# One gathered tile in 56 of a graph layer is fetched by 128 single-row copies from SyncE and ScalarE

## Chip, cores and metric

The kernel runs on one core of one Trainium2 chip. The metric is the device time of one execution in microseconds (us); a comparison uses the median of several runs. The engines are TensorE (PE), VectorE (DVE), ScalarE (ACT), GpSimd (POOL) and SyncE (SP). Each has its own list of instructions and they meet at semaphores.

## What is computed

A layer of a graph network over N = 6250 nodes and E = 106250 edges, D = 96 features, float32. The edges are sorted by their target `dst`.

```python
h = jnp.maximum(_layernorm(x, axis=-1), 0.0)
msg = jax.nn.relu(h[src] + edge_attr)
aggr = jax.ops.segment_sum(msg, dst, num_segments=x.shape[0])
y = h + aggr
y = jax.nn.relu(y @ W1 + b1) @ W2 + b2
out = x + h + jax.nn.relu(y)
```

The costly part is `h[src]`: 106250 rows of 384 bytes from places that the data gives.

## The kernel before

**Groups.** The edges are worked through in 104 groups of 1024, eight tiles of 128 edges (`EG` = 8). Groups go round through four slots (`NS` = 4, slot s = g mod 4), so a *round* is four groups; there are 25 rounds and a last one of four groups. Each slot has one buffer each for the row numbers (`idx`), the gathered rows (`hsrc`), the edge features (`msg`) and the selection matrices (`pick`).

**Two ways to fetch rows.** h is first computed, stored to HBM as `h_rows` and kept in SBUF as a three-part bf16 `table`. Of a group's eight tiles, seven (`PG` = 7) are fetched by GpSimd, one indirect DMA of 128 rows each (`gather`, L429). The eighth is fetched by TensorE: VectorE builds 0/1 matrices (`choose`, L750) from a broadcast list of row numbers (`src_all`), TensorE multiplies them with the table (49 products, L1014), and VectorE adds the three parts into the last tile of `hsrc` (L761).

**One group, engine by engine.**
- SyncE (`load_group`): waits until group g-4 is summed (`summed`), issues the number list `idx` (L303) and the broadcast list (L309), waits until group g-4 is multiplied (`multiplied`), issues the edge features in two transfers (L315, L316). Once a round it stores a finished block of the output (L334).
- GpSimd: waits for `idx`, issues seven gathers.
- VectorE: makes `choose` for group g+1, adds the parts of group g, waits for the gathers, sums `msg += hsrc` (L784), then adds the window of group g-1 to `sums` (L798).
- ScalarE: relu of `msg` (L532), then the `pick` matrices of the next group (L523, L527); once a round the first layer's relu of a finished block (L584).
- TensorE: fetches the eighth tile of group g+1 (L1014), then multiplies `msg` with `pick` (L986), and once a round the two small layers.

All loops are hardware loops, one body of a round; the loop counter lives in a register, so addresses in a loop are computed in registers. Outside the loops addresses are constants. The order on each engine is the order of the code; no scheduler moves it.

**Around the start.** While the first two rounds run, SyncE stores h (L357); after round 1 VectorE forms x + h in `xk`, and SyncE writes it to HBM and reads it back in another layout (L363 to L366), between the loads of groups 11 and 12.

Of the kernel before, what the change touches and what calls it, by code (L numbers as in the profile page):

```python
# [21 lines left out]
I32 = mybir.dt.int32  # L22
# [6 lines left out]
def gnn_kernel(nc, x, src, dst, edge_attr, W1, b1, W2, b2, out):  # L29
# [23 lines left out]
    FG = 6  # L53
    NX = 3
    late = [-(-(FG - s) // NS) for s in range(NS)]
    assert NS < FG <= FR * NS
# [11 lines left out]
    LAG = 3  # L68
    EARLY = ROUNDS - LAG
    AJ = 8  # L70
    assert NM + P == P * (-(-N // P))
# [28 lines left out]
    with ExitStack() as ctx:  # L100
# [79 lines left out]
        hsrc = [sb(f"hsrc{s}", [P, EG * D]) for s in range(NS)]  # L180
        msg = [sb(f"msg{s}", [P, EG * D]) for s in range(NS)]

        t_hsrc = sb("t_hsrc", [TE, D])
# [44 lines left out]
        h_copied = sem("h_copied")  # L228
        idx_in = sems("idx_in")
        idx_last = sems("idx_last")  # L230
# [12 lines left out]
        multiplied = sems("multiplied")  # L243
        added = sems("added")
        wave_hi = sem("wave_hi")
        wave_rest = sem("wave_rest")
# [42 lines left out]
        def landed(s, rnd):  # L289
# [3 lines left out]
            return 16 * late[s] + 16 * PG * (rnd + 1)  # L293

        block = ctx.enter_context(nc.Block())


        @block.sync
        def _(sp):
            def load_idx(g, s, rnd):  # L300
                if rnd is not FIRST:
                    sp.wait_ge(summed[s], rnd)
                sp.dma_start(idx[s][:, 0:PG], src_main[:, bass.ds(g, 1), :]).then_inc(idx_in[s], 16)  # L303
                if isinstance(g, int) and g < FG:
                    sp.dma_start(idx[s][:, PG:EG], src_last[:, g, :]).then_inc(idx_last[s], 16)
# [12 lines left out]
            def load_part(s, rnd):  # L318

                sp.wait_ge(summed[s], rnd)  # L320
                sp.dma_start(idx[s][:, 0:RT], src_part).then_inc(idx_in[s], 16)
# [4 lines left out]
            def load_group(g, s, rnd):  # L326
                load_idx(g, s, rnd)
# [12 lines left out]
            for s in range(2):  # L340
                load_idx(s, s, FIRST)
            sp.dma_start(xk[0:WHOLE, 0:TA * D], x_rows[0:WHOLE, 0:TA * D]).then_inc(half_in[0], 16)
            sp.dma_start(xk[WHOLE:P - 1, 0:TA * D], x_rows[WHOLE:P - 1, 0:TA * D]).then_inc(half_in[0], 16)
            sp.dma_start(xk[P - 1:P, 0:TA * D], x_end[:, 0:TA * D]).then_inc(half_in[0], 16)
            for s in range(2, NS):
                load_idx(s, s, FIRST)
            for s in range(NS):
# [10 lines left out]

            for g in range(NS, (FR + 1) * NS):
                load_group(g, g % NS, g // NS)  # L360

            sp.wait_ge(xh_done, 1)
            sp.dma_start(xh_table, xk[:, :]).then_inc(xh_stored, 16)  # L363
            sp.wait_ge(xh_stored, 16)
            sp.dma_start(xm, xh_main).then_inc(xh_in, 16)
            sp.dma_start(xt[0:NT, :], xh_rows[NM:N, :]).then_inc(xh_in, 16)  # L366
            with sp.Fori(FR + 1, LAG + 1) as i:
                for s in range(NS):
                    load_group(i * NS + s, s, i)

            with sp.Fori(LAG + 1, ROUNDS) as i:
                for s in range(NS):
                    load_group(i * NS + s, s, i)
                store_block(i - (LAG + 1), i - LAG)
            for s in range(PEELED - 1):
                load_group(ROUNDS * NS + s, s, ROUNDS)
            load_part(PEELED - 1, ROUNDS)
# [35 lines left out]
        def _(pool):  # L413
# [21 lines left out]

            for s in range(NX):
                pool.wait_ge(idx_in[s], 16)
                pool.wait_ge(idx_last[s], 16)
                for j in range(EG):
                    nc.gpsimd.indirect_dma_start(  # L440
                        out=hsrc[s][:, j * D:(j + 1) * D], out_offset=None, in_=x,
                        in_offset=bass.IndirectOffsetOnAxis(ap=idx[s][:, j:j + 1], axis=0),
                    ).then_inc(gathered[s], 16)
            pool.wait_ge(h_stored, 32)
            pool.wait_ge(tail_in, 32)
            for g in range(NX, FR * NS):
                s, rnd = g % NS, g // NS
                pool.wait_ge(idx_in[s], 16 * (rnd + 1))
# [8 lines left out]
            with pool.Fori(16 * (FR + 1), 16 * (ROUNDS + 1), 16) as arrived:  # L457
                for s in range(NS):
                    pool.wait_ge(h_stored, 32)
                    pool.wait_ge(idx_in[s], arrived)  # L460
                    gather(idx[s], hsrc[s], gathered[s], range(PG))
            for s in range(PEELED):
                pool.wait_ge(idx_in[s], 16 * (ROUNDS + 1))
                if s < PEELED - 1:
                    gather(idx[s], hsrc[s], gathered[s], range(PG))
# [19 lines left out]
        def _(act):  # L485
# [101 lines left out]
            for s in range(NS):  # L587
                relu(s, 1)
            with act.Fori(FR, LAG) as i:
                for s in range(NS):  # L590
                    relu(s, i)
            act.wait_ge(weights_in, 64)
            with act.Fori(LAG, ROUNDS) as i:
                for s in range(FB + 1):
                    relu(s, i)
                layer1(0, i - (LAG - 1))
                for s in range(FB + 1, NS):
                    relu(s, i)
            for s in range(PEELED - 1):
# [31 lines left out]
        def _(dve):  # L631
# [121 lines left out]

            def group(g, s, rnd, last=False):

                fetches = not last and (not isinstance(g, int) or g >= FG)
                if not last and (not isinstance(g, int) or FG <= g + 1 < NF):
                    choose_rows(g + 1, (s + 1) % NS, rnd + (s + 1) // NS)
                if fetches:
                    dve.wait_ge(fetched[1], g - (FG - 1))  # L760
                    nc.vector.tensor_reduce(hsrc[s][:, PG * D:EG * D],  # L761
                                            row_ps[s % 2][:, 0:PARTS * D].rearrange("p (c d) -> p d c", c=PARTS),
                                            AX.X, ALU.add).then_inc(rows_summed, 1)
                    dve.wait_ge(rows_summed, g - (FG - 1))
                dve.wait_ge(attr_in[s], 32 * (rnd + 1))
                if isinstance(g, int) and g < NX:
                    row_moments(s)
                    dve.wait_ge(e_scaled[s], 1)
                    nc.vector.scalar_tensor_tensor(msg[s][:, :], hsrc[s][:, :], 0.0, msg[s][:, :], ALU.max, ALU.add  # L769
                                                   ).then_inc(summed[s], 1)  # L770
                elif last:
                    for n, (j0, j1) in enumerate(last_steps):
                        if n:
                            add_window(g - 1, s - 1, rnd)
                            dve.wait_ge(last_gathered, 16 * (RT - j0))
                        else:
                            dve.wait_ge(gathered[s], landed(s, rnd - 1) + 16 * j1)
                        part = slice(j0 * D, j1 * D)
                        nc.vector.tensor_tensor(msg[s][:, part], msg[s][:, part], hsrc[s][:, part], ALU.add
                                                ).then_inc(summed[s], 1)  # L780
                    return
                else:
                    dve.wait_ge(gathered[s], landed(s, rnd))
                    nc.vector.tensor_tensor(msg[s][:, :], msg[s][:, :], hsrc[s][:, :], ALU.add).then_inc(summed[s], 1)  # L784
                if rnd is not FIRST or s > 0:
# [70 lines left out]
            dve.wait_ge(chosen[1], FR * NS - FG)  # L856
            with dve.Fori(FR, LAG) as i:
                for s in range(NS):
                    group(i * NS + s, s, i)

            dve.wait_ge(xh_in, 32)
            dve.wait_ge(h_stored, 32)
            with dve.Fori(LAG, ROUNDS) as i:
                for s in range(NS):
                    group(i * NS + s, s, i)
                finish_block(i - LAG, 0, i - (LAG - 1))
            for s in range(PEELED):
# [280 lines left out]
```

## Time and profile before

| | |
|---|---|
| median of 3 runs | 963.78 us (962.38 to 966.0) |
| the profiled execution | 965.0 us, its span 963.0 us |
| PE busy | 817.5 us, 85% of the span |
| POOL busy | 722.2 us, 75% |
| DVE busy | 604.0 us, 63% |
| ACT busy | 420.8 us, 44% |
| TensorE's mean granted clock | 0.953 of full speed |
| HBM traffic | 100 GB/s over the span |

The profile comes from one execution; its rows count from the start of the span. An engine's busy time leaves out register instructions and the time in which it issues DMAs; GpSimd's gathers are shown with a duration of their own, and what lies between two of them is shown as idle time with the word "issue". SPq and ACTq are DMA issues of SyncE and ScalarE: the time that the engine spends to hand over one transfer, not the transfer.

### The profile page before, as it was taken

What the parts mean: (1) busy time and instruction counts of PE and PEld (TensorE: products, weight loads), DVE (VectorE), ACT (ScalarE), POOL (GpSimd) and SP (SyncE); (2) the same over time, 40 slices, a digit from 0 to 9 for tenths busy, and PEclk for the clock granted to TensorE, in tenths of its full rate; (3) what the DMA queues carried; (4) which work ended last, traced back from release to release, by engine and by line L of the source; (5) the groups of instructions that cost most, each with busy time, mean ns of one, the idle gap of its engine ahead of it and who ended that gap; (6) DMA issues with size and microseconds to landing.
All of it is one profiled execution on the core that took longest, in us unless ns stands there. A gap on an engine that the chain in (4) does not pass through costs nothing.

```text
span 963.0 us, 19738 instructions
## 1 busy us (share of the span) xinstructions
PE 817.5 (85%) x6623; PEld 651.5 (68%) x6623; DVE 604.0 (63%) x883; ACT 420.8 (44%) x1108; POOL 722.2 (75%) x744
## 2 busy tenths in 40 slices
PE   0256989889989999889899999889989998999984
PEld 0135777767767777767777777767767776777773
DVE  6865856666666566656666665665675666656651
ACT  3885433443443344334434443443444344434432
POOL 6887877777777777777777777777777777777773
PEclk9966999999999999999999999999999999999995
DMA  8423574433433443343333333433433343343321
GB/s 214 133 65 94 182 199 99 99 80 97 101 83 96 101 101 84 95 100 96 82 101 98 94 90 94 101 84 93 101 84 94 100 101 87 92 101 100 85 69 33
DMA packets 91574, 96.38 MB, mean 100 GB/s; under 512 B 47084, under 2 KB 65902, under 8 KB 90917
## 3 DMA queue, kind: packets, MB, share of 16 engines
q1 hardware_dynamic: 67470, 58.48, 22.2%
q0 software_dynamic: 23488, 36.08, 17.1%
q10 hardware_dynamic: 598, 1.60, 0.7%
q8 instruction: 9, 0.15, 0.1%
q14 instruction: 9, 0.07, 0.0%
HBM read 88.87 MB, written 7.22 MB: 100 GB/s over the span
## 4 chain that ended last, share of the span: by engine, by line
POOL 68%; issue 24%; ACT 1%; PE 1%; DVE 1%; POOLq 1%; DMA 0%; SPq 0%; DVEq 0%
POOL hsrc L429 68%; ACT pick L523 0%; ACT sums L557 0%; POOLq L457 0%; DMA hsrc<-h_rows,idx 0%; PE tr_ps L997 0%; DMA idx<-src 0%; PE tr_ps L1033 0%; POOLq L100 0%; ACT pick L527 0%; DVE e_stats L726 0%; PE win_ps L986 0%; POOLq L460 0%; DVE msg L769 0%; DVE hsrc L667 0%
## 5 line engine op out<-in xcount | busy, mean ns | idle before, releaser
L429 POOL DMA_INDIRECT hsrc<-h_rows,idx x709 | 693.3, 978 | 216.1 <-issue 215.8
L1014 PE MATMUL row_ps<-table,choose 128*128 128x288 bf16 x4753 | 613.5, 290 | 26.1 <-DVE choose L750 25.8
L1014 PEld LDWEIGHTS row_ps<-table,choose 128*128 128x128 bf16 x4753 | 465.1, 99 | 157.3 <-DVE choose L750 26.8
L750 DVE TENSOR_TENSOR choose<-col_ids,const_ps 128x3200 bf16<-128x3200 bf16 x194 | 338.9, 1785 | 12.1 <-PE row_ps L1014 6.7
L532 ACT ACTIVATE msg<-msg 128x768 f32<-128x768 f32 x103 | 86.8, 843 | 506.3 <-DVE msg L784 505.1
L784 DVE TENSOR_TENSOR msg<-msg,hsrc 128x768 f32<-128x768 f32 x100 | 96.8, 968 | 290.1 <-DMA hsrc<-h_rows,idx 290.0
L986 PE MATMUL win_ps<-pick,msg 128*96 128x80 f32 x1660 | 169.6, 258 | 66.7 <-ACT msg L532 63.5
L523 ACT ACTIVATE pick<-node_id,less_rel 128x80 f32<-128x80 f32 x830 | 219.0, 346 | 0.0
L986 PEld LDWEIGHTS win_ps<-pick,msg 128*96 128x96 f32 x1660 | 158.1, 172 | 89.3 <-issue 85.8
L527 ACT ACTIVATE pick<-pick 128x640 f32<-128x640 f32 x104 | 76.5, 736 | 3.3
L761 DVE TENSOR_REDUCE hsrc<-row_ps 128x96 f32<-128x288 f32 x97 | 43.7, 451 | 0.0
L440 POOL DMA_INDIRECT hsrc<-x,idx x24 | 26.6, 1109 | 11.2 <-issue 7.0
L742 DVE TENSOR_SCALAR src_off<-src_all,row 128x128 bf16<-128x128 int32 x97 | 28.8, 297 | 3.7 <-issue 3.7
L798 DVE TENSOR_TENSOR sums<-sums,win_ps 96x80 f32 x104 | 24.1, 232 | 6.9 <-ACT sums L557 3.6
L745 DVE COPY const_ps<-src_off 128x64 int32<-128x64 int32 x97 | 22.1, 228 | 3.3
L1033 PE MATMUL tr_ps<-sums,w 96*96 (+1 forms) x48 | 17.0, 440 | 4.0 <-DVE sums L798 3.4
L997 PE MATMUL tr_ps<-ident,hk 128*96 128x128 f32 x49 | 11.0, 379 | 10.6 <-ACT sums L557 10.6
L997 PEld LDWEIGHTS tr_ps<-ident,hk 128*96 128x96 f32 x49 | 7.2, 172 | 14.1 <-issue 13.8
L974 PE MATMUL y_ps<-ident,tail_rel 1*10 1x1 f32 x1 | 0.2, 167 | 17.5 <-DVE tail_rel L704 17.5
L968 PE MATMUL tr_ps<-ident,rel_row 104*128 104x104 f32 x8 | 1.6, 386 | 15.1 <-DVE span L676 15.1
L840 DVE SCALAR_TENSOR_TENSOR hk<-y_ps,xk 128x192 f32 (+1 forms) x23 | 8.2, 358 | 9.6 <-PE y_ps L1040 9.5
L1040 PE MATMUL y_ps<-w2b,act 97*128 97x96 f32 x92 | 13.9, 275 | 0.0
(101 smaller groups left out, 146.4 us busy)
## 6 DMA issues: line engine op xcount, KB each, us to landing
msg<-edge_attr SPq DMA_DIRECT2D x103, 336.0 KB
hsrc<-h_rows,idx POOLq DMA_INDIRECT x709, 2.5
src_all<-src SPq DMA_DIRECT2D x97, 64.0 KB, 3.0
msg<-edge_attr SPq DMA_DIRECT2D x103, 48.0 KB
xh_rows<-xk SPq DMA_DIRECT2D x1, 2352.0 KB
xk<-xh_rows SPq DMA_DIRECT2D x1, 2304.0 KB
out<-hk SPq DMA_DIRECT2D x24, 96.0 KB
idx<-src SPq DMA_DIRECT2D x103, 3.5 KB
```

The source lines that it names most:

```text
L429: nc.gpsimd.indirect_dma_start(out=hsrc_s[:, j * D:(j + 1) * D], out_offset=None, in_=h_rows, in_offset=bass.IndirectOffsetOnAxis(ap=idx_s ...
L440: nc.gpsimd.indirect_dma_start(out=hsrc[s][:, j * D:(j + 1) * D], out_offset=None, in_=x, in_offset=bass.IndirectOffsetOnAxis(ap=idx[s][:, ...
L523: last = nc.scalar.activation(pick[s][:, j, :], node_id[:, :], ACT.Abs, bias=less_rel[:, bass.ds(g, 1), j])
L527: nc.scalar.activation(pick[s][:, 0:tiles, :], pick[s][:, 0:tiles, :], ACT.Relu, bias=1.0, scale=-1.0).then_inc(picked[s], 1)
L532: nc.scalar.activation(msg[s][:, :], msg[s][:, :], ACT.Relu).then_inc(relu_done[s], 1)
L742: nc.vector.tensor_scalar(src_off[:, :], src_all[s][:, :], row0[:, 0:1], None, ALU.subtract).then_inc(src_off_ready, 1)
L750: nc.vector.tensor_tensor(choose[:, k0:k1, :], col_ids[:, k0:k1, :], src_ps.unsqueeze(1).broadcast_to([P, k1 - k0, P]), ALU.is_equal).then ...
L761: nc.vector.tensor_reduce(hsrc[s][:, PG * D:EG * D], row_ps[s % 2][:, 0:PARTS * D].rearrange("p (c d) -> p d c", c=PARTS), AX.X, ALU.add). ...
L784: nc.vector.tensor_tensor(msg[s][:, :], msg[s][:, :], hsrc[s][:, :], ALU.add).then_inc(summed[s], 1)
L798: nc.vector.tensor_tensor(sums[:, bass.ds(first, WIN)], sums[:, bass.ds(first, WIN)], win_ps[s % 2][0:D, 0:WIN], ALU.add).then_inc(added[s ...
L986: last = nc.tensor.matmul(win_ps[s % 2][0:D, 0:WIN], msg[s][:, j * D:(j + 1) * D], pick[s][:, j, :], start=(j == 0), stop=(j == tiles - 1))
L1014: last = nc.tensor.matmul(row_ps[s % 2][:, 0:PARTS * D], choose[:, k, :], table[:, k, :, :].rearrange("p c d -> p (c d)"), start=(k == 0), ...
```

## The change

Two rounds, an even and an odd one, now form a loop body, a *pair* q = 2, 4, ..., 22 (`PAIRED` = 24); q = 2 is written out, the other ten are a loop. The last group of a pair, 4q+7 in slot 3 (`RS`), is gathered into a buffer of its own, `hsrc_rows`, and GpSimd gathers only six of its seven tiles. The seventh is copied row by row: SyncE copies 80 rows, ScalarE 48. Each loads the row numbers as a list (`ix_sp`, `ix_act`), reads eight at a time into registers, and issues eight copies of 384 bytes. The batches of eight lie between the other work as `SP_BATCHES` and `ACT_BATCHES` say: SyncE 2, 1, 2, 1, 2, 1, 1, 0 behind the loads of groups 4q+3 to 4q+10, ScalarE one behind each of the first six relu and pick steps of the pair. VectorE waits for `sp_rows_in` and `act_rows_in` before the sum of group 4q+7. With q = 2 the move of x + h comes behind SyncE's first two batches. `idx_in` is split into an even and an odd semaphore for each slot. Rounds 24 and 25 are as before and stand outside the loop.

```diff
+    RS = NS - 1
+    BR = 8
+    SP_ROWS = 80
+    ACT_ROWS = P - SP_ROWS
+    SP_BATCHES = (2, 1, 2, 1, 2, 1, 1, 0)
+    ACT_BATCHES = (1, 1, 1, 1, 1, 1, 0, 0)
...
+        def row_numbers(ix, r0, engine):
+
+            at = ix[0:1, :].rearrange("o (r j) -> o j r", j=PG)[:, PG - 1, r0:r0 + BR]
+            return nc.values_load_multi_w_load_instructions(at, engines=(engine,), min_val=0, max_val=N - 1)[1]
...
+            def load_group(g, s, rnd, odd, listed=None):
+                load_idx(g, s, rnd, odd)
                 if not isinstance(g, int) or g >= FG:
                     load_src_all(g, s)
+                if listed is not None:
+                    sp.wait_ge(ix_sp_in, listed)
                 load_attr(g, s, rnd)
...
+            def copy_rows(n):
+
+                for b in range(sum(SP_BATCHES[:n]), sum(SP_BATCHES[:n + 1])):
+                    for r, row in enumerate(row_numbers(ix_sp, b * BR, mybir.EngineType.SP)):
+                        p = b * BR + r
+                        sp.dma_start(hsrc_rows[p:p + 1, (PG - 1) * D:PG * D], h_rows[bass.ds(row, 1), :]
+                                     ).then_inc(sp_rows_in, 16)
...
+            def load_pair(q):
+
+                sp.dma_start(ix_sp[:, :], src_groups[bass.ds(q * NS + (NS + RS), 1), 0:SP_ROWS * PG]
+                             ).then_inc(ix_sp_in, 16)
+                load_group(q * NS + RS, RS, q, 0, q * 8)
+                copy_rows(0)
+                if q is FR:
+                    move_xh()
                 for s in range(NS):
+                    load_group(q * NS + (NS + s), s, q + 1, 1)
+                    copy_rows(1 + s)
+                if q is not FR:
+                    store_block(q - LAG, q - (LAG - 1))
+                for s in range(RS):
+                    load_group(q * NS + (2 * NS + s), s, q + 2, 0)
+                    copy_rows(1 + NS + s)
+                store_block(q - (LAG - 1), q - (LAG - 2))
...
+                for s in range(NS):
+                    pool.wait_ge(h_stored, 32)
+                    pool.wait_ge(idx_odd[s], arrived)
+                    if s == RS:
+                        gather(idx[s], hsrc_rows, gathered[s], range(PG - 1))
+                    else:
+                        gather(idx[s], hsrc[s], gathered[s], range(PG))
...
+            def relu_pair(q):
+
+                act.dma_start(ix_act[:, :], src_groups[bass.ds(q * NS + (NS + RS), 1), SP_ROWS * PG:GPE]
+                              ).then_inc(ix_act_in, 16)
+                act.wait_ge(ix_act_in, q * 8)
                 for s in range(NS):
+                    relu(s, q)
+                    copy_rows(s)
+                    if s == FB and q is not FR:
+                        layer1(0, q - (LAG - 1))
+                for s in range(NS):
+                    relu(s, q + 1)
+                    copy_rows(NS + s)
+                    if s == FB:
+                        layer1(0, q - (LAG - 2))
...
+                    if by_copy:
+                        dve.wait_ge(sp_rows_in, pair * (8 * SP_ROWS))
+                        dve.wait_ge(act_rows_in, pair * (8 * ACT_ROWS))
```

On SyncE, in the loop before, this stands between the edge features of slot 2 and those of slot 3 (L303 the number list, L309 the broadcast list, L315 and L316 the edge features; ISA is a register instruction):

```order
L316 DMA msg<-edge_attr 128x96
L303 ISA [waits summed3]
L303 DMA idx<-src 128x7
L309 ISA
L309 DMA src_all<-src 128x128
L315 ISA [waits multiplied3]
L315 DMA msg<-edge_attr 128x672
```

In the pair's loop body the same place, ahead of slot 3's second load, has one batch between them (L322 is the read of eight numbers with its checks, L398 the copies):

```order
L345 DMA msg<-edge_attr 128x96
L322 TENSOR_LOAD ix_sp
L322 ISA x16
L398 ISA
L398 DMA hsrc_rows<-h_rows 1x96
...
L398 ISA
L398 DMA hsrc_rows<-h_rows 1x96
L332 DMA idx<-src 128x7 [waits summed3]
L338 ISA
L338 DMA src_all<-src 128x128
L344 ISA [waits multiplied3]
L344 DMA msg<-edge_attr 128x672
```

The load of slot 3 has moved behind one register load, 24 register instructions and eight one-row copies (of which two are shown). Elsewhere in the pair there are two batches or none at such a place.

On ScalarE, in the loop before, a relu follows the picks of its group at once (L523 and L527 picks, L532 relu):

```order
L523 ACTIVATE pick<-node_id,less_rel 128x80
L527 ACTIVATE pick<-pick 128x640 [waits apart1]
L532 ACTIVATE msg<-msg 128x768 [waits summed1]
L523 ISA [waits multiplied2]
```

In the pair's loop body the relu of slot 1 (L599) has a batch ahead of it:

```order
L594 ACTIVATE pick<-pick 128x640 [waits apart1]
L322 TENSOR_LOAD ix_act
L322 ISA x16
L661 ISA
L661 DMA hsrc_rows<-h_rows 1x96
...
L661 ISA
L661 DMA hsrc_rows<-h_rows 1x96
L599 ACTIVATE msg<-msg 128x768 [waits summed1]
L590 ISA [waits multiplied2]
```

The relu of six groups in eight stands behind such a batch.

## Rows read from the trace of the kernel before

**Rows 1.** The page: the chain that ended last, and GpSimd's gathers.
```profile
POOL 68%; issue 24%; ACT 1%; PE 1%; DVE 1%; POOLq 1%; DMA 0%; SPq 0%; DVEq 0%
...
L429 POOL DMA_INDIRECT hsrc<-h_rows,idx x709 | 693.3, 978 | 216.1 <-issue 215.8
```

**Rows 2.** The waits, whole span: who waited for whom; total, times, longest.
```profile
ACT msg L532 <- DVE msg L784: 505.1, 100, 8.2
DVE msg L784 <- DMA hsrc<-h_rows,idx: 290.0, 94, 7.2
POOL hsrc L429 <- issue: 215.8, 708, 0.3
...
POOL hsrc L429 <- DMA idx<-src: 0.3, 1, 0.3
```

**Rows 3.** The windows view: each engine's busy time, granted clock, DMA share.
```profile
core 0: us, PE busy (x) PEld busy (x) DVE busy (x) ACT busy (x) POOL busy (x), PEclk, DMA share, GB/s
...
500.00:900.00 400.00, 367.87 (x3026) 292.43 (x3024) 252.32 (x328) 165.85 (x461) 303.30 (x318) 0.98 0.39 95
```

**Rows 4.** The timeline of one group, about 504 us: start, duration, engine, line.
```profile
503.84 0.99 DVE L784 TENSOR_TENSOR msg<-msg,hsrc 128x768 f32<-128x768 f32 x1 [2.11 <-DMA hsrc<-h_rows,idx]
...
505.01 0.33 SPq L303 DMA_DIRECT2D idx<-src  x1
...
505.53 0.33 SPq L309 DMA_DIRECT2D src_all<-src  x1
...
505.85 1.55 PE L986 MATMUL win_ps<-pick,msg 128*96 128x80 f32 x16
...
507.58 0.33 SPq L315 DMA_DIRECT2D msg<-edge_attr  x1
...
508.09 0.33 SPq L316 DMA_DIRECT2D msg<-edge_attr  x1
```

**Rows 5.** The same view: SyncE, an edge issue and the store behind it.
```profile
181.56 0.33 SPq L316 DMA_DIRECT2D msg<-edge_attr  x1
182.20 0.37 SPq L334 DMA_DIRECT2D out<-hk  x1
```

**Rows 6.** The same view: SyncE's issues of one partition, at the start.
```profile
3.94 0.23 SPq L344 DMA_DIRECT2D xk<-x  x1
...
15.66 0.28 SPq L352 DMA_DIRECT2D w2b<-L_gnn_b  x1
15.98 0.31 SPq L353 DMA_DIRECT2D b1c<-L_gnn_b  x1
```

**Rows 7.** The same view: SyncE around its two register reads near the end.
```profile
922.21 0.80 SPq L324 DMA_DIRECT2D msg<-edge_attr  x2
924.43 34.94 SPq L334 DMA_DIRECT2D out<-hk  x3
```

**Rows 8.** The same view: SyncE from the xh store to the loads behind it.
```profile
112.16 0.43 SPq L363 DMA_DIRECT2D xh_rows<-xk  x1
...
126.67 2.23 SPq L303 DMA_DIRECT2D idx<-src  x1
...
129.89 1.26 SPq L316 DMA_DIRECT2D msg<-edge_attr  x1
131.20 0.43 SPq L303 DMA_DIRECT2D idx<-src  x1
131.67 0.43 SPq L309 DMA_DIRECT2D src_all<-src  x1
```

**Rows 9.** The DMA view: one queue's packets, bytes, share; one issue's size, landing.
```profile
q0 software_dynamic: 23488, 36.08, 17.1%
...
src_all<-src SPq DMA_DIRECT2D x97, 64.0 KB, 3.0
```

**Rows 10.** The timeline: first and last of GpSimd's last 41 gathers.
```profile
899.79 0.94 POOL L429 DMA_INDIRECT hsrc<-h_rows,idx  x1 [0.30 <-issue]
...
949.72 0.94 POOL L429 DMA_INDIRECT hsrc<-h_rows,idx  x1 [0.30 <-issue]
```

More of the change, by code:

```diff
@@ L54, in gnn_kernel @@
     NX = 3
+    RS = NS - 1
[4 more added lines that the diff above has]
+    ACT_BATCHES = (1, 1, 1, 1, 1, 1, 0, 0)
+    assert sum(SP_BATCHES) * BR == SP_ROWS and sum(ACT_BATCHES) * BR == ACT_ROWS
     late = [-(-(FG - s) // NS) for s in range(NS)]
@@ L69, in gnn_kernel @@
     EARLY = ROUNDS - LAG
+    PAIRED = ROUNDS - 1
+    assert LAG == FR + 1 and FR == 2 and PAIRED % 2 == 0 and PEELED == NS
     AJ = 8
@@ L244, in gnn_kernel @@
         added = sems("added")
+        ix_sp_in = sem("ix_sp_in")
+        ix_act_in = sem("ix_act_in")
+        sp_rows_in = sem("sp_rows_in")
+        act_rows_in = sem("act_rows_in")
         wave_hi = sem("wave_hi")
@@ L293, in landed, with landed_in_pair @@
             return 16 * late[s] + 16 * PG * (rnd + 1)
+        def landed_in_pair(s, q, odd):
+            before = 16 * late[s] + 16 * PG * FR + (2 * PG - (s == RS)) * 8 * (q - FR)
+            return before + 16 * PG + (16 * (PG - (s == RS)) if odd else 0)
+        def row_numbers(ix, r0, engine):
+            at = ix[0:1, :].rearrange("o (r j) -> o j r", j=PG)[:, PG - 1, r0:r0 + BR]
+            return nc.values_load_multi_w_load_instructions(at, engines=(engine,), min_val=0, max_val=N - 1)[1]
         block = ctx.enter_context(nc.Block())
@@ L371, in _ @@
[L371 to L374, printed above, removed]
+            for g in range(NS, FR * NS + RS):
+                load_group(g, g % NS, g // NS, g // NS % 2)
+            def copy_rows(n):
[4 more added lines that the diff above has]
+                                     ).then_inc(sp_rows_in, 16)
@@ L752, in choose_rows, with group @@
                         src_ps.unsqueeze(1).broadcast_to([P, k1 - k0, P]), ALU.is_equal).then_inc(chosen[b], 1)
-            def group(g, s, rnd, last=False):
+            def group(g, s, rnd, last=False, pair=None, odd=False):
+                by_copy = pair is not None and odd and s == RS
+                rows = hsrc_rows if by_copy else hsrc[s]
                 fetches = not last and (not isinstance(g, int) or g >= FG)
@@ L782, in group @@
                 else:
-                    dve.wait_ge(gathered[s], landed(s, rnd))
-                    nc.vector.tensor_tensor(msg[s][:, :], msg[s][:, :], hsrc[s][:, :], ALU.add).then_inc(summed[s], 1)
+                    if by_copy:
+                        dve.wait_ge(sp_rows_in, pair * (8 * SP_ROWS))
+                        dve.wait_ge(act_rows_in, pair * (8 * ACT_ROWS))
+                    if isinstance(rnd, int) and rnd < FR:
+                        dve.wait_ge(gathered[s], landed(s, rnd))
+                    elif pair is None:
+                        dve.wait_ge(gathered[s], landed_in_pair(s, PAIRED, rnd == ROUNDS))
+                    else:
+                        dve.wait_ge(gathered[s], landed_in_pair(s, pair, odd))
+                    nc.vector.tensor_tensor(msg[s][:, :], msg[s][:, :], rows[:, :], ALU.add).then_inc(summed[s], 1)
                 if rnd is not FIRST or s > 0:
@@ L856, in _, with group_pair @@
             dve.wait_ge(chosen[1], FR * NS - FG)
-            with dve.Fori(FR, LAG) as i:
+            def group_pair(q):
                 for s in range(NS):
[L859 to L863, printed above, removed]
-                for s in range(NS):
-                    group(i * NS + s, s, i)
-                finish_block(i - LAG, 0, i - (LAG - 1))
+                    group(q * NS + s, s, q, pair=q)
+                if q is FR:
+                    dve.wait_ge(xh_in, 32)
+                    dve.wait_ge(h_stored, 32)
+                else:
+                    finish_block(q - LAG, 0, q - (LAG - 1))
+                for s in range(NS):
+                    group(q * NS + (NS + s), s, q + 1, pair=q, odd=True)
+                finish_block(q - (LAG - 1), 0, q - (LAG - 2))
+            group_pair(FR)
+            with dve.Fori(FR + 2, PAIRED, 2) as q:
+                group_pair(q)
+            for s in range(NS):
+                group(PAIRED * NS + s, s, PAIRED)
+            finish_block(PAIRED - LAG, 0, PAIRED - (LAG - 1))
             for s in range(PEELED):
```

80 lines of the change are left out of this document (47 added, 33 removed).

## The prediction

> **What bounds the kernel now.** I read the page's busy times and its chain first. GpSimd and its own issue time make up 92% of the chain that ended last, TensorE 1% [rows 1]. The waits say the same from the other side: GpSimd's 709 row gathers [rows 1] are almost always held by their own issue, 0.3 us each, and once, for 0.3 us, by a list of numbers [rows 2]. VectorE waits 290.0 us for gathers to land, ScalarE 505.1 us for VectorE, 100 times, 5.05 us each [rows 2]. In the stretch from 500 to 900 us 318 gathers take 400 us, 1.258 us each [rows 3]. A group has seven, so 8.8 us. TensorE is busy 367.87 of those 400 us, 8.1 us a group [rows 3]: it could follow a period of 8.1 us and no shorter. So the time is the number of GpSimd's gathers times about 1.26 us, plus what stands before and behind.
>
> **SyncE's budget now.** SyncE is a helper with slack, and the change spends it, so I counted it in its issue rows [rows 4]. VectorE's sum ends at 504.83 (503.84 and 0.99); the number list is issued at 505.01, 0.18 later; list and broadcast list end at 505.86; then SyncE waits for the window product, which ends at 507.40, and issues two edge transfers from 507.58 to 508.42. Without waits that is 0.18 + 0.85 + 0.18 + 0.84 = 2.05 us a group. A store with its lead runs from 181.89 to 182.57, 0.68 us [rows 5]. SyncE runs about three groups ahead of GpSimd's need: the list of group g+4 goes out when group g is summed.
>
> **What the change removes.** Eleven pairs of rounds (q = 2, 4, ..., 22), each with one gather less in 56. 11 x 1.258 = 13.8 us off GpSimd, if nothing else ends later. The span would be 963.0 - 13.8 = 949.2. The period of eight groups falls from 70.4 to 55 x 1.258 = 69.2, 8.65 a group, above TensorE's 8.1.
>
> **What it adds on SyncE, for each eight groups:** ten batches of (one register load of eight numbers, sixteen register instructions, eight copies with a register instruction each).
>
> - One copy. The trace of before has single-partition issues: 0.23 us, and 0.28 with 0.04 behind it to the next [rows 6]. I take 0.26 (the middle). Where the address comes from a register the gap is not 0.04 but 0.19: 505.34 to 505.53 [rows 4]. So 0.26 + 0.19 = 0.45 us, eight are 3.6. Bounds: 0.23 + 0.04 = 0.27 (register work hidden) and 0.33 + 0.19 = 0.52, the full-size issue [rows 4]; 2.2 to 4.2.
> - One batch read. Nothing of before reads eight numbers at once. The nearest rows: SyncE's last two edge issues end at 923.01, then it reads and checks two single flags, and the store issues at 924.43 [rows 7]. 1.42 less a gap of 0.04 is 0.69 for one read with its check. A further number costs at least nothing and at most a whole 0.69, so a batch's read is between 0.69 and 5.5. I take the part that a register step costs in the loop, 0.19 - 0.04 = 0.15, for each of the seven further numbers: 0.69 + 1.05 = 1.74, nearer the low end, since one load fetches all eight.
> - So a batch is b = 5.34 us (bounds 2.9 and 9.7; by the nearest rows between 5.0 and 6.0: copies at 0.42 to 0.47, reads at 1.6 to 2.3), and ten are 53.4.
>
> SyncE's other work in those eight groups: 8 x 2.05 = 16.4; two stores 1.4; the list of row numbers 0.5; the wait for it, 3.0 us from issue to landing as for the broadcast list [rows 9], of which 1.6 passes in issuing list, list and broadcast list: 1.4; loop 0.2. Sum 19.9. **With the copies 73.3 us, against 69.2 that GpSimd needs.** SyncE's waits for sums and products vanish when it runs late, so it becomes the bound. The point at which that happens is b = (69.2 - 19.9) / 10 = 4.93 us.
>
> **The sum.** SyncE issues the xh store at 112.16 [rows 8]; before that the change only adds the list. Then 2 batches, 10.7, to 122.9. The xh transfers and the next group's four issues took from 112.16 to 131.15 [rows 8], 19.0: to 141.9. Eight more batches 42.7, six unrolled loads of four issues 0.47 apart [rows 8], 11.4, one store 0.4: to 196.4. Ten pairs in the loop, 733: to 929.4. The last list of the loop (group 98) is issued 2.7 before that (2.05 and 0.68) and lands 3.0 later, 929.7. Before, the last 41 gathers, those of groups 98 to 103, began from 899.79 to 949.72, 1.248 us apart [rows 10]; GpSimd alone would now be there at 886.0. They take 41 x 1.248 = 51.2: to 980.9, and 12.3 follow the last one (949.72 + 0.94 to 963.0) [rows 10]: span 993.2. The profiled execution's own time is 965.0, 2.0 over its span, and the median of the runs is 1.2 below it: 993.2 + 2.0 - 1.2 = **994 us**. As a rule: 950 plus 110 us for each microsecond that b exceeds 4.94.
>
> Who then waits: GpSimd for the number lists, and VectorE, once in eight groups, for the rows. Behind VectorE's wait for the rows (group 4q+7) stand its sum, the window addition and the choose matrices of two groups on, so ScalarE and TensorE follow; SyncE itself then needs that sum for the next load of slot 3. The last batch is out 3.2 us before SyncE reaches that wait (a load, a store, the row-number list); its rows land in 3.0, and the sum takes 1.0: about 1 us a pair, while the list is in flight anyway, so it lies in the 1.4 taken for that.
>
> **ScalarE.** Six batches in eight groups, 32.0 us, and a wait of about 2 for its list, against 8 x 5.05 = 40.4 us of waiting for VectorE [rows 2]. It fits; in the six groups it runs 0.3 us over each, so its relu comes up to 1.7 late, which TensorE's 0.5 us a group in hand and the two free groups take back. Cost nothing; if its b were over 6.4 it would be the bound instead.
>
> **The transfers.** A gather packet costs 17.1% of 16 engines over 963 us for 23488 packets, 0.112 us [rows 9]. 128 more, even all on one of the 16 engines, are 14.3 us in 70: that engine goes from a share of 0.39 [rows 3] to 0.59. Hidden. The Trainium skill ("DMA: Bandwidth & Descriptors", Why a DMA increments its semaphore by 16 and not by 1) says that a one-partition copy does run on one engine; no row here shows it.
>
> **Rivals.**
>
> *GpSimd stays the bound; faster (0.30).* If b is under 4.94, SyncE keeps its lead and the 13.8 us come through: 963.8 - 13.8 = 950 us. For it: copies at 0.23 + 0.19 = 0.42 and checks cheaper than 0.15 give 3.4 + 1.4 = 4.8, and the lag of the first pair (about 15 us by the xh transfers) is inside SyncE's lead of three groups. Against it: both terms must be at their low ends. From b = 4.94 on it fails; this is the other side of my forecast. The Trainium skill ("DMA: Bandwidth & Descriptors", Issuing engines are not separate DMA queues) calls the sequencer's time to initiate a DMA usually small beside the DMA itself; by that rule this rival would hold, and the time would be 950. The rows make it 0.45 us of issue for a copy of 384 bytes, repeated 80 times.
>
> *A near draw (0.10).* b between 5.03 and 5.12: gain and stall cancel, 959 to 968 us.
>
> *The forecast (0.50).* b from 5.12 to 6.0: 969 to 1066 us, likeliest 994.
>
> *The eight numbers cost as eight reads, or the copies queue (0.10).* A read of 0.69 for each number makes b = 3.6 + 5.5 = 9.1, so 950 + 110 x 4.2 = 1408 us. Or copies that land one after another, 3.0 us each: 80 x 3.0 = 240 us for a pair, some 2,700 us for eleven. Against the second: list and broadcast list are issued 0.52 apart and the latter still lands in 3.0 [rows 4, 9]. Against the first: the step of 0.15. Between 1066 and these lies the rest of the tail.
>
> **The numbers.** Predicted 994 us, the likeliest case. The range must reach to the GpSimd-bound case, which alone has 0.30, so it starts at 947, and ends at 1066 (b = 6.0): 0.13 is left out, most of it above. The likeliest case's own range is 969 to 1066. A measurement of this kernel tells about 0.5%, 5 us, from no change: faster than 959 has 0.30, within 0.10, slower than 968.6 has 0.60.
>
> **What would show it.** In the profile after: GpSimd with 698 gathers still at 1.25 us each, but waiting for the number lists, 40 us or so in all; SyncE's waits for sums and products nearly gone inside the loop; one-row issues spaced 0.45 us; 5.3 us from a batch's first issue back to the end of the issue before it; pairs repeating every 73 us. VectorE's sum of every eighth group held by the copied rows. Wrong if GpSimd still waits for nothing but its own issue (then b is under 4.94, and the time 950), if ScalarE's relu is what TensorE waits for in most groups, or if the spacing of the copies grows beyond 0.5 us, which would be a queue and not an issue cost.

## The result: 1251.7 us, 30% slower, with SyncE as the bound

The changed kernel takes 1251.7 us (median of 4 runs, 1250.5 to 1252.1) against 963.1 us for the kernel before on the same chip. The ratio is 1.300, 95% interval 1.296 to 1.304. Its profiled span is 1248.4 us. The forecast was 994 us, at most 1066.

The page of the changed kernel, for the chain that ended last and for three groups of instructions:

```profile
SPq 60%; issue 22%; PE 7%; ACT 3%; DVE 2%; DMA 2%; DVEq 1%
SPq L322 28%; SPq L398 21%; PE row_ps L1124 5%; SPq L332 3%; SPq L345 2%; SPq L344 2%; SPq L338 2%; PE win_ps L1096 2%; DMA hsrc_rows<-h_rows 1%; ACT pick L590 1%; SPq L365 1%; DMA xh_rows<-xk 1%; ACT sums L624 1%; ACT msg L599 0%; DVE msg L884 0%
...
L486 POOL DMA_INDIRECT hsrc<-h_rows,idx x632 | 630.8, 998 | 476.1 <-DMA idx<-src 295.5
...
L832 DVE TENSOR_SCALAR src_off<-src_all,row 128x128 bf16<-128x128 int32 x97 | 29.6, 305 | 309.3 <-DMA src_all<-src 307.9
...
L884 DVE TENSOR_TENSOR msg<-msg,hsrc_rows 128x768 f32<-128x768 f32 x11 | 10.5, 958 | 129.1 <-DMA hsrc_rows<-h_rows 117.6
```

In [rows 1] the chain was 68% GpSimd with 24% of its own issue. Now it is 60% SyncE's queue, and its two largest lines are L322, the read of row numbers with its checks, and L398, the single-row copies. GpSimd waits 295.5 us for number lists, where it had waited once for 0.3 us [rows 2]. VectorE waits 307.9 us for the broadcast lists and 117.6 us for the copied rows. All of these are transfers that SyncE issues.

The windows view for 500 to 900 us has the columns of [rows 3]:

```profile
500.00:900.00 400.00, 290.69 (x2186) 229.39 (x2187) 189.21 (x245) 121.72 (x339) 223.88 (x229) 0.84 0.29 71
```

There are 229 gathers where there were 318. All engines do less in the same time. TensorE, busy for 290.69 us of the 400 in place of 367.87, has a granted clock of 0.84 in place of 0.98.

SyncE itself waits for almost nothing in the loop. These are all its waits from 300 to 1180 us (total, times, longest):

```profile
SPq L365 <- DVE hk L940: 4.2, 9, 0.7
SPq L344 <- DMA ix_sp<-src: 0.3, 1, 0.3
```

So its time goes into its own instructions. The timeline of SyncE shows a store, the jump back to the loop's head, and the first loads and batches of a pair (start, duration, line; a row of x16 runs over sixteen copies and the read between them):

```profile
503.06 0.36 SPq L365 DMA_DIRECT2D out<-hk  x1
506.55 0.27 SPq L411 DMA_DIRECT2D ix_sp<-src  x1
...
508.74 0.33 SPq L345 DMA_DIRECT2D msg<-edge_attr  x1
513.21 10.86 SPq L398 DMA_DIRECT2D hsrc_rows<-h_rows  x16
524.34 0.36 SPq L332 DMA_DIRECT2D idx<-src  x1
...
525.94 0.33 SPq L345 DMA_DIRECT2D msg<-edge_attr  x1
530.40 3.19 SPq L398 DMA_DIRECT2D hsrc_rows<-h_rows  x8
533.79 0.36 SPq L332 DMA_DIRECT2D idx<-src  x1
```

An edge issue ends at 509.07 and the next load's lead begins at 524.16 (524.34 less 0.18). So two batches take 15.1 us. The single one from 526.27 to 533.61 takes 7.34. Over the ten batches of this pair the mean is **7.47 us a batch, where 5.34 was taken**. Before the list at 506.55 there are 3.1 us in which SyncE issues nothing and waits for nothing: the jump back. Over the nine jumps of the loop this gap is 3.0 to 4.0 us, 3.3 in the mean.

The view by source line shows what a batch is made of (duration in ns as min/median/max, then first and last start). L322 is the read with its checks, L398 the copies, L411 the list that begins each pair (its MOVE is there only in the loop, so the loop's first pair begins at 214.3):

```profile
L322 SPq FUSED_REGOPS  x880: 147/147/178, 112.9 to 1177.3; - x176
L322 SPq SEQ_ASSERT  x880: 18/18/33, 113.1 to 1177.5; - x176
...
L322 SPq TENSOR_LOAD <-ix_sp x110: 1851/1872/1985, 111.0 to 1173.3; - x110
```

```profile
L398 SPq FUSED_REGOPS  x880: 37/37/47, 115.3 to 1180.5; - x176
L398 SPq MOVE hsrc_rows<-h_rows x880: 29/29/37, 115.4 to 1180.6; - x176
L398 SPq DMA_DIRECT2D hsrc_rows<-h_rows x880: 224/228/303, 115.5 to 1180.6; - x176
```

```profile
L411 SPq DMA_DIRECT2D ix_sp<-src x11: 258/266/288, 103.6 to 1090.4; - x11
L411 SPq MOVE ix_sp<-src x10: 29/38/39, 214.3 to 1090.3; - x10
```

The load of eight numbers takes 1.87 us. The copies are 0.41 us apart (eight span 3.19 us: 3.19 - 0.23 over seven steps is 0.42), 3.3 for eight. What is left of 7.47 is 2.3 us, the eight checks with a few gaps. The read with its checks is therefore about 4.2 us, where 1.74 was taken.

GpSimd's timeline where two batches hold up a list (in brackets, how long the engine stood idle before it, and for what):

```profile
526.74 0.94 POOL L486 DMA_INDIRECT hsrc<-h_rows,idx  x1 [5.94 <-DMA idx<-src]
```

The list goes out at 524.34 and the gather starts 2.4 us later; GpSimd has stood idle for 5.94 us.

### The profile page after: what moved, and what is told of

It reads as the page before. It is cut to its first block, busy times and chain, and to the rows that moved or that the text cites. A ratio compares the mean times of both kernels' runs of the same rounds, so it can differ in the third digit from the quotient of the medians.

```text
span 1248.4 us, 26751 instructions
## 1 busy us (share of the span) xinstructions
PE 875.6 (70%) x6623; PEld 693.3 (56%) x6623; DVE 608.7 (49%) x883; ACT 420.5 (34%) x1108; POOL 724.8 (58%) x733
## 3 DMA queue, kind: packets, MB, share of 16 engines
q0 software_dynamic: 23136, 35.54, 13.8%
## 4 chain that ended last, share of the span: by engine, by line
SPq 60%; issue 22%; PE 7%; ACT 3%; DVE 2%; DMA 2%; DVEq 1%
SPq L322 28%; SPq L398 21%; PE row_ps L1124 5%; SPq L332 3%; SPq L345 2%; SPq L344 2%; SPq L338 2%; PE win_ps L1096 2%; DMA hsrc_rows<-h_rows 1%; ACT pick L590 1%; SPq L365 1%; DMA xh_rows<-xk 1%; ACT sums L624 1%; ACT msg L599 0%; DVE msg L884 0%
## 5 line engine op out<-in xcount | busy, mean ns | idle before, releaser
L486 POOL DMA_INDIRECT hsrc<-h_rows,idx x632 | 630.8, 998 | 476.1 <-DMA idx<-src 295.5
L1124 PE MATMUL row_ps<-table,choose 128*128 128x288 bf16 x4753 | 668.9, 306 | 177.5 <-DVE choose L840 177.5
L1124 PEld LDWEIGHTS row_ps<-table,choose 128*128 128x128 bf16 x4753 | 493.4, 105 | 335.2 <-DVE choose L840 172.7
L599 ACT ACTIVATE msg<-msg 128x768 f32<-128x768 f32 x103 | 86.7, 842 | 731.2 <-DVE msg L884 423.9
L1096 PE MATMUL win_ps<-pick,msg 128*96 128x80 f32 x1660 | 183.1, 271 | 135.3 <-ACT msg L599 133.1
L1096 PEld LDWEIGHTS win_ps<-pick,msg 128*96 128x96 f32 x1660 | 174.1, 185 | 150.4 <-issue 146.8
L832 DVE TENSOR_SCALAR src_off<-src_all,row 128x128 bf16<-128x128 int32 x97 | 29.6, 305 | 309.3 <-DMA src_all<-src 307.9
L884 DVE TENSOR_TENSOR msg<-msg,hsrc 128x768 f32<-128x768 f32 x89 | 85.6, 962 | 20.6 <-DMA hsrc<-h_rows,idx 11.0
L486 POOL DMA_INDIRECT hsrc_rows<-h_rows,idx x66 | 64.9, 984 | 22.2 <-issue 21.4
L884 DVE TENSOR_TENSOR msg<-msg,hsrc_rows 128x768 f32<-128x768 f32 x11 | 10.5, 958 | 129.1 <-DMA hsrc_rows<-h_rows 117.6
L651 ACT ACTIVATE act<-tr_ps,b1c 96x256 f32<-96x256 f32 (+1 forms) x25 | 11.4, 457 | 70.0 <-issue 64.1
L1150 PEld LDWEIGHTS y_ps<-w2b,act 97*128 97x128 f32 x92 | 13.0, 202 | 15.7 <-ACT act L651 15.4
```

What stands on the lines that cost most here:

```text
L486: nc.gpsimd.indirect_dma_start(out=hsrc_s[:, j * D:(j + 1) * D], out_offset=None, in_=h_rows, in_offset=bass.IndirectOffsetOnAxis(ap=idx_s ...
L599: nc.scalar.activation(msg[s][:, :], msg[s][:, :], ACT.Relu).then_inc(relu_done[s], 1)
L884: nc.vector.tensor_tensor(msg[s][:, :], msg[s][:, :], rows[:, :], ALU.add).then_inc(summed[s], 1)
L1096: last = nc.tensor.matmul(win_ps[s % 2][0:D, 0:WIN], msg[s][:, j * D:(j + 1) * D], pick[s][:, j, :], start=(j == 0), stop=(j == tiles - 1))
L1124: last = nc.tensor.matmul(row_ps[s % 2][:, 0:PARTS * D], choose[:, k, :], table[:, k, :, :].rearrange("p c d -> p (c d)"), start=(k == 0), ...
```

## Experiments

Each is an edit of the changed kernel unless said otherwise. "Pair" is the mean distance of the list issues that begin a pair, inside the loop. The edits are shown in part.

**1. Copies without reads or checks.**

```diff
-for r, row in enumerate(row_numbers(ix_sp, b * BR, mybir.EngineType.SP)):
+for r, row in enumerate(range(b * BR, (b + 1) * BR)):
...
```

ScalarE's loop has the same edit, and the copies take `h_rows[row:row + 1, :]`.

> The changed kernel, but the 128 copied rows of a pair have fixed numbers (row p of h_rows goes to partition p), so no numbers are read into registers and none are checked; the lists are still loaded, the copies are as many and as large and go to the same places. The rows are other rows than the data asks for. Theory (SyncE's time to work through a batch is the bound, and most of it is the register read): a batch falls from 7.6 us to eight copies of about 0.3, 2.4 us, far under the 4.94 at which SyncE is full, GpSimd is the bound again: 950 us. Rival (the 1408 small transfers themselves, or their landing, hold the kernel): over 1150 us, and VectorE still waits over 100 us for copied rows.

Measured: 956.6 us, ratio 0.994 (0.991 to 0.997). The pair is 70 us and the chain is GpSimd's again:

```profile
POOL 69%; issue 23%; ACT 1%; PE 1%; DVE 1%; POOLq 1%; DMA 0%; SPq 0%; DVEq 0%
```

Its timeline of SyncE, with the jump (463.66 to 464.23) and two batches between two loads:

```profile
463.30 0.36 SPq L365 DMA_DIRECT2D out<-hk  x1
464.23 0.25 SPq L411 DMA_DIRECT2D ix_sp<-src  x1
...
466.76 4.81 SPq L398 DMA_DIRECT2D hsrc_rows<-h_rows  x16
471.85 0.37 SPq L332 DMA_DIRECT2D idx<-src  x1
```

The edge issue ahead of them ends at 466.71 (466.38 and 0.33) and the next load's lead begins at 471.67 (471.85 less 0.18). So without reads a batch is 2.5 us, and all 1408 copies (880 and 528) are hidden. It is not the copies or their transfers that cost 290 us; it is how their addresses reach the registers. Copies at fixed addresses follow each other 0.30 us apart, those at an address from a register 0.41.

**2. Reads without checks.**

```diff
-nc.values_load_multi_w_load_instructions(at, engines=(engine,), min_val=0, max_val=N - 1)[1]
+nc.values_load_multi_w_load_instructions(at, engines=(engine,), min_val=0, max_val=N - 1,
+    skip_runtime_bounds_check_because="src holds node numbers")[1]
```

> The changed kernel without the bounds check of each number (two register instructions a number, 0.25 us by the trace after, 2.0 a batch). Theory: a batch falls from 7.6 to 5.6 us, and by 110 us for each microsecond of a batch over 4.94 the time is 950 + 110 x 0.7 = about 1027 us. Rival (transfers or ScalarE bound): it falls by less than half of that, over 1140 us.

Measured: 1000.5 us, ratio 1.041 (1.038 to 1.043), pair 73.8. SyncE's timeline:

```profile
490.07 0.36 SPq L366 DMA_DIRECT2D out<-hk  x1
491.00 0.25 SPq L412 DMA_DIRECT2D ix_sp<-src  x1
...
493.89 0.33 SPq L346 DMA_DIRECT2D msg<-edge_attr  x1
496.31 8.47 SPq L399 DMA_DIRECT2D hsrc_rows<-h_rows  x16
505.04 0.36 SPq L333 DMA_DIRECT2D idx<-src  x1
```

Two batches from 494.22 to 504.86 are 10.6 us, 5.3 each. The checks cost 7.47 - 5.3 = 2.2 us a batch, 0.27 for each number. Together with something that I had not looked for they are 251 of the 289 us: the gap at the loop's jump has shrunk from 3.3 us in the mean to 0.6.

**3 and 4. One engine's copies alone.** In each, the other engine's rows are not fetched, and VectorE doesn't wait for them. The third:

```diff
-ACT_BATCHES = (1, 1, 1, 1, 1, 1, 0, 0)
+ACT_BATCHES = (0,) * 8
```

The fourth has `SP_BATCHES = (0,) * 8` in its place.

> The changed kernel without ScalarE's 48 copies and their reads (those 48 rows of the tile stay unfetched; ScalarE still loads its list). Theory (SyncE is the bound): nearly nothing, 1235 to 1252 us. Rival (ScalarE's batches, 7.5 us against its 5.05 us of waiting, hold the kernel): under 1100 us.

> The changed kernel without SyncE's 80 copies and their reads (those 80 rows stay unfetched; SyncE still loads its list). Theory: SyncE is free; ScalarE needs 8 x 3.7 for its own work, 0.9 for the first layer, 2 for its list and 6 x 7.5 = 45 for the batches, 77.5 us a pair against GpSimd's 69.2, so ScalarE is now the bound: about 949 + 11 x 8.3 = 1040 us at most, and 950 if its lateness is taken up elsewhere. Rival (ScalarE alone explains the loss): about 1250 us.

Measured: SyncE's copies alone 1249.9 us, ratio 1.299 (1.296 to 1.303), pair 97.3, the full loss. ScalarE's alone 1021.3 us, ratio 1.063 (1.059 to 1.066), pair 77.2, with this chain:

```profile
ACTq 35%; ACT 23%; PE 16%; issue 14%; DVE 8%; DVEq 0%
```

Each engine alone would have made the kernel slower. Together they cost what the slower one costs, since they run side by side.

**5 and 8. How much fewer gathers are worth.** The fifth leaves the eleven tiles out altogether; the eighth has only ScalarE's 48 copies of fixed rows.

```diff
-SP_BATCHES = (2, 1, 2, 1, 2, 1, 1, 0)
-ACT_BATCHES = (1, 1, 1, 1, 1, 1, 0, 0)
+SP_BATCHES = (0,) * 8
+ACT_BATCHES = (0,) * 8
```

> The changed kernel with no row copied and no number read: GpSimd fetches six tiles of every eighth group, and the seventh tile of those groups is left as it is, so 11 tiles are not fetched at all. The two lists are still loaded. This is the most that the change can bring. Theory: 11 gathers of 1.25 us, 13.8 us less, 948 us on this chip, and the gathers' total stretch over their usual 0.944 us (28.6 us before, 35.5 without reads) back near 28.6. Rival (TensorE or the pair loop takes part of the gain): 955 us with the stretch near 28.6.

> Fixed rows and no reads, as before, and ScalarE's 48 copies alone (SyncE's 80 rows stay unfetched). If the small copies stretch GpSimd's gathers, in proportion to their number, the stretch is 28.6 + 6.9 x 48/128 = 31 us and the time about 951; if the stretch comes from elsewhere in the changed kernel it is 35 us as without reads, about 956.

Measured: 956.8 us without any copies, ratio 0.994 (0.992 to 0.996); 952.8 us with ScalarE's, ratio 0.989 (0.986 to 0.991). So the most that this change can give is about 7 to 11 us, not 13.8. The page of the fifth has GpSimd's gathers in two groups:

```profile
L486 POOL DMA_INDIRECT hsrc<-h_rows,idx x632 | 622.1, 984 | 192.7 <-issue 192.4
...
L486 POOL DMA_INDIRECT hsrc_rows<-h_rows,idx x66 | 65.6, 994 | 20.1 <-issue 20.1
```

687.7 us for 698 gathers is 985 ns each, where the kernel before had 978 [rows 1]. A second profile of the kernel before was taken for this:

> The kernel before, profiled once more, to see how much the stretch of GpSimd's gathers over their usual 0.944 us scatters between executions: 28.6 us in its first profile, 30.4 to 35.5 in the versions that GpSimd bounds. If it comes out at 33 or more, the missing part of the 13.8 us is scatter of a profile; if at 28 to 29, the versions with the long loop body do stretch the gathers more.

```profile
L429 POOL DMA_INDIRECT hsrc<-h_rows,idx x709 | 689.9, 973 | 216.1 <-issue 215.8
```

It took 964.6 us, ratio 1.001 to its own other runs. Against 973 to 978 ns the gathers of run 5 are 7 to 12 ns longer, 5 to 8 us over 698, which is about the size of what is missing. The number of copies does not order them: the mean is 982 ns in run 8 with 48 copies, and 988 in run 1 with 128, while GpSimd waits for nothing but its issue in all of these. Two profiles of one kernel differ by 5 ns, so part of it can be scatter. Why the gathers are longer is open.

**6. Fewer rows for SyncE, no checks.**

```diff
-SP_ROWS = 80
-SP_BATCHES = (2, 1, 2, 1, 2, 1, 1, 0)
-ACT_BATCHES = (1, 1, 1, 1, 1, 1, 0, 0)
+SP_ROWS = 72
+SP_BATCHES = (2, 1, 1, 1, 2, 1, 1, 0)
+ACT_BATCHES = (1, 1, 1, 1, 1, 1, 1, 0)
```

The checks are left out as in run 2.

> No checks, and the rows split 72 to SyncE and 56 to ScalarE. A batch is about 5.3 us on SyncE and 5.1 on ScalarE. Theory: SyncE 19.9 + 9 x 5.3 = 67.6 us a pair, under GpSimd's 69.2; ScalarE 8 x 3.7 + 0.9 + 2 + 7 x 5.1 = 68.2, just under; so GpSimd is the bound again and the time is that of the version without reads, 954 to 960 us, faster than before by about half a per cent. Rival (bursts and waits between the engines, not the sums, decide): 965 to 990 us.

Measured: 971.7 us, ratio 1.009 (1.007 to 1.011), pair 71.7. From run 2 one batch less should have given 73.8 - 5.3 = 68.5, below what GpSimd needs (69.9 in run 5). The timeline of SyncE says why it did not:

```profile
471.90 0.36 SPq L366 DMA_DIRECT2D out<-hk  x1
475.87 0.27 SPq L412 DMA_DIRECT2D ix_sp<-src  x1
```

The jump gap is back, 3.6 us here, in a loop body that is shorter than that of run 2 (337 instructions of SyncE in its trace against 362). So it isn't the length of the body alone.

**7. Four numbers at a time.**

```diff
-BR = 8
+BR = 4
...
```

Each place has twice as many batches, so the copies are the same.

> The changed kernel with numbers read four at a time, twice as many reads. If a read costs 0.3 us and 0.22 for each further number (0.30 for one, 1.87 for eight), a read of four takes 0.97 us and a pair grows by 20 x 0.97 - 10 x 1.87 = 0.7 us on SyncE: about 1260 us. If a read of several numbers costs 1.87 whatever their count, a pair grows by 18.7 us and the time is about 1455 us.

Measured: 1300.2 us, ratio 1.350 (1.346 to 1.354). The load of four:

```profile
L322 SPq TENSOR_LOAD <-ix_sp x220: 1042/1111/1322, 110.0 to 1227.6; - x110
```

Four numbers 1.11 us, eight 1.87: (1.87 - 1.11) / 4 = 0.19 us for each further number. Between four and eight the load is paid by the number, with some 0.35 on top. A single number is cheaper than this line: the two single loads of the kernel before took 0.47 and 0.28 us. The Trainium skill ("Runtime: NRT & Kernel Launch", Instruction fetch mechanics) gives about 200 ns a register for a TENSOR_LOAD, in bulk too; it speaks of loads from HBM, and the 0.19 here, from SBUF, agrees with it.

**9, 10 and 12. The same loops at other places in the instruction list.** Idle waits (on a semaphore that has long been reached) ahead of the loop leave its body as it is and change where it lies. Run 10 shifts SyncE's body of run 2 by 180 instructions; run 9 shifts the bodies of run 6 by 48 on SyncE and 90 on ScalarE. All of these runs are without checks.

```diff
+for _ in range(SHIFT_SP):
+    sp.wait_ge(idx_last[0], 16)
```

> The version without checks (80/48), SyncE's loop shifted by 180 idle instructions. If the place of the body decides, its jump back now costs about 3 us instead of 0.23, a pair 76.5 instead of 73.7, and the time goes from 1000 to about 1030 us. If not, it stays at 1000.

Run 10: 1026.0 us, ratio 1.064 (1.061 to 1.066), pair 76.7, 25.6 us slower than run 2, whose loop has the same instructions (the kernel before took 963.8 and 961.6 us on the two chips). Its jump:

```profile
497.76 0.36 SPq L367 DMA_DIRECT2D out<-hk  x1
501.66 0.27 SPq L415 DMA_DIRECT2D ix_sp<-src  x1
```

From 0.6 us (run 2) to 3.5. The nine gaps have a mean of 3.4 us against 0.57; nine times 2.8 are 26 us, as much as the two profiles differ (spans of 1024.7 and 998.7 us).

> The 72/56 version without checks, with idle waits put in front of both helpers' loops, 48 instructions on SyncE and 90 on ScalarE, where both have nothing to do. Nothing else changes. In the traces so far the jump back to the start of the pair's loop costs SyncE 0.23 us in the version without checks (80/48) and 2.6 to 3.6 in the 72/56 one, whose body is shorter; if that hangs on where the body lies against blocks of instructions, this shift removes it: SyncE's pair falls from 71.7 to about 68.9, under GpSimd's 69 to 70, and the time from 971.7 to 955 to 962, faster than before. Rival (the jump costs by the body's content, or the ring of waits decides): no change, 968 to 973.

Run 9: 969.2 us, ratio 1.005 (1.003 to 1.007), only 2.5 us better than run 6, though the gap is down to 0.6 us and the pair to 69.7:

```profile
474.54 0.36 SPq L367 DMA_DIRECT2D out<-hk  x1
475.46 0.25 SPq L415 DMA_DIRECT2D ix_sp<-src  x1
```

GpSimd's timeline shows two stops ahead of the loop:

```profile
47.59 0.94 POOL L490 DMA_INDIRECT hsrc<-h_rows,idx  x1 [9.49 <-DMA h_rows<-hk]
```

```profile
152.51 0.94 POOL L490 DMA_INDIRECT hsrc<-h_rows,idx  x1 [7.85 <-DMA idx<-src]
```

The first is put down to my own idle waits in a row, 90 instructions on ScalarE, which delayed h (in run 12, where they are spread, it is gone). The second is the first pair: its two batches stand ahead of the x + h transfers and of the next load. Run 12 mends both, by spreading the waits over the groups ahead of the loop and by this:

```diff
-copy_rows(0)
 if q is FR:
     move_xh()
+copy_rows(0)
```

> The kernel of the run before with shifted loops (72 rows on SyncE, 56 on ScalarE, no range checks), with two edits outside the loop: the idle waits that shift the loop bodies are spread over the groups ahead of the loop in which SyncE and ScalarE wait anyway, and the transfers of x + h in the first pair stand ahead of the two batches. In the run before, GpSimd stood still twice, for 9.5 us at 48 us (behind ScalarE's 180 idle waits in a row) and for 7.9 us at 152 us (behind two batches and the transfers of x + h), and inside the loop the pairs came 70 us apart. If those two are what that kernel lost, the stretch at 48 us goes and that at 152 us shrinks: 969.2 - 9.5 = 960 with the second unchanged, 952 with both gone, ratio 0.988 to 0.996, pairs still 69 to 70 us apart. Rival: SyncE and ScalarE are still what the loop waits for, and the lead at its start was only eaten up later: then about 965 to 969, ratio 1.002 to 1.005.

Run 12: **958.2 us, ratio 0.992 (0.990 to 0.994), faster than the kernel before** by 7 us, as much as leaving the tiles out (run 5). Its chain, and GpSimd's larger group:

```profile
POOL 54%; issue 24%; SPq 8%; PE 4%; ACT 3%; DMA 2%; DVE 1%; POOLq 0%; DVEq 0%; ACTq 0%
```

```profile
L491 POOL DMA_INDIRECT hsrc<-h_rows,idx x632 | 622.9, 986 | 193.3 <-issue 191.3
```

GpSimd waits for little but its own issue: 2.0 us in all for number lists. SyncE's jump is short (463.77 to 464.33, 0.6 us). ScalarE's is still long (466.37 to 468.73, 2.4 us), and GpSimd does not wait for it:

```profile
463.41 0.36 SPq L370 DMA_DIRECT2D out<-hk  x1
464.33 0.25 SPq L416 DMA_DIRECT2D ix_sp<-src  x1
```

```profile
465.63 0.74 ACT L599 ACTIVATE pick<-pick 128x640 f32<-128x640 f32 x1
468.73 0.25 ACTq L674 DMA_DIRECT2D ix_act<-src  x1
```

## Why the prediction was wrong, step by step

**What bounds the kernel before: right.** Run 1 and run 5 are GpSimd-bound again as soon as the helpers fit.

**SyncE becomes the bound beyond b = 4.93 us: right.** The chain, the two SyncE waits left in the loop, and run 3 (SyncE's copies alone give 1249.9 us) show it. The runs lie on both sides of the threshold: at 2.5 us a batch (run 1) GpSimd is the bound, at 5.3 (run 2) SyncE, by 4 us a pair. Worked out from run 2 and from run 5's pair of 69.9, the threshold is (69.9 - 73.8 + 53.2) / 10 = 4.93; no run lies close to it.

**One copy, 0.45 us: near.** Measured 0.41, so eight are 3.3 and not 3.6. The forecast that its issue and not its transfer is what counts held: 80 copies a pair are 33 us of SyncE's time for 384 bytes each.

**The rival that GpSimd stays the bound (0.30): did not happen,** as b was far from 4.94. The Trainium skill ("DMA: Bandwidth & Descriptors", Issuing engines are not separate DMA queues) has a rule beside it, that the time to initiate a DMA is usually small; by it the time would have been 950. For the copies alone run 1 comes out that way, 956.6 us. It is the reading of their addresses that takes SyncE past the threshold.

**The batch read, 1.74 us: the step that failed.** The prediction took "the part that a register step costs in the loop" for each further number, 0.15. That step is address arithmetic, 37 and 29 ns of register work (as in the L398 rows). A further number costs 0.19 in the load (run 7) and 0.27 in its check (run 2), 0.46 together: three times as much, 4.2 us a batch. The check was to be had from the trace of before, in the view by source line of the last of the two register reads of [rows 7], where I had read only the gap between the issues around them:

```profile
L380 SPq TENSOR_LOAD <-redo x1: 281/281/281, 923.9 to 923.9; - x1
L380 SPq FUSED_REGOPS  x1: 152/152/152, 924.2 to 924.2; - x1
L380 SPq SEQ_ASSERT  x1: 18/18/18, 924.4 to 924.4; - x1
```

Load, check and gaps run from 923.9 to 924.4. The two check instructions are 0.17 us of it, already more than the 0.15 taken for load and check together. The rival "the eight numbers cost as eight reads", with a chance of 0.10, was close to what happened: eight reads of 0.5 us are 4 us. It overshot (1408 us), since its 0.69 is a mean over this read and the slower one ahead of it:

```profile
L379 SPq TENSOR_LOAD <-outside x1: 468/468/468, 923.1 to 923.1; - x1
```

**SyncE's other work, 19.9 us a pair: too low by 2.7.** 97.3 a pair (1090.3 less 214.3 in the L411 rows, over nine) less ten batches of 7.47 is 22.6. The loop was put at 0.2 us, and from store to list its jump takes 3.3 in the mean, 0.6 without the stall, while the wait for the list (1.4) mostly vanished. That jump is the second thing missed.

**The sum: the rule holds with the measured terms.** 950 + 110 x (7.47 - 4.94) = 1228, and nine jumps that are 2.75 us longer (3.32 in the mean, less 0.57 in run 2) are 25: 1253, against 1251.7 measured. That it is so close is partly luck: for run 2 (5.32 a batch, short jumps) the same rule gives 992 where 1000.5 was measured. Position by position: the loop began at 214.3 in place of 196.4, and ten pairs of 97.3 in place of 73.3 add 240, so 993 + 18 + 240 = 1251 for the span, against 1248.4.

**ScalarE "fits": wrong, and hidden.** It was said to become the bound if its b were over 6.4. Its batch is about 7.2 us in the trace, from the start of the read to the end of the last copy, so six are 43 us against 40.4 of slack, and its long jump adds some 2 us. Run 4 shows a pair of 77.2 us for it alone; in the full change it lies behind SyncE's 97.3.

**13.8 us off GpSimd: half to three quarters came.** Run 5, with nothing added, gives 6.9 us of it (0.6%, interval 0.4 to 0.8), run 8 gives 10.8. In run 5 the gathers themselves were 5 to 8 us longer in sum.

**"The lag of the first pair is inside SyncE's lead": wrong** where GpSimd could have been the bound: GpSimd stood idle for 7.9 us there in run 9. It decided nothing at 1251.7 us.

**The transfers, hidden: right.** Run 1 makes all of them, at 956.6 us. Its page counts 1760 packets more than that of run 5 on the queue of SyncE, for 880 copies: two packets for each, so a copy is not spread over the 16 engines, as the prediction had it.

## What to carry to other kernels

A read of data into registers is not a cheap step that one load amortizes. Price it by the number, load and check apart, from the view by source line, which lists register instructions that the timeline and the busy times leave out; a span between two issues can be made up of anything. When a helper engine is given work, sum up all that its sequencer does, with the jump of its loop, and put the batches behind, not ahead of, what others wait for.

## What the runs showed of the hardware that was not expected

**From the store to the next list, over a hardware loop's jump back, SyncE took 0.6 us or about 3, by where the body lies.** The same instructions, shifted: 0.6 against 3.5 us (runs 2 and 10), and the other way round 3.6 against 0.6 (runs 6 and 9). The pages of the profiles count 19 packets of the instruction queue in run 2, 65 in run 10 (SyncE's jump long), 110 in run 6 (SyncE's and ScalarE's), 20 in run 9 and 65 in run 12 (ScalarE's). The line of run 10:

```profile
q14 instruction: 65, 0.53, 0.2%
```

The Trainium skill ("Runtime: NRT & Kernel Launch", Instruction fetch mechanics) says that an engine holds two blocks of 256 instructions and that a taken branch to a place outside them has to fetch its target first. The packet counts and the effect of the shift fit it. By these figures, as an estimate, SyncE's 522 instructions a pair in the changed kernel (counted in its trace) are more than two blocks wherever they lie, so the checks would have cost the short jump as well; and run 6's 337 can lie across three blocks. No run moved a body step by step over such an edge, so the place of the edge is not shown.

**Prices on SyncE's sequencer, here:** a number read into a register 0.19 us and 0.35 for the load (from four and eight numbers; a single one 0.28 to 0.47 in all); a range check on it 0.27; a copy of one row at a register's address 0.41, at a fixed one 0.30.

**Open:** why GpSimd's gathers last longer in the doubled loop (982 to 988 ns in runs 1, 5 and 8, against 973 to 978), and how much of that is scatter.
